# Graph attention and expert layer: three chunk buffers, x rows a chunk earlier, all edge signs on ScalarE

**Trace summary.** One profiled execution on the slowest core, in us unless ns is written; L12 is line 12 of the kernel. 1 busy time (PEld: TensorE's weight loads), 2 busy tenths in 40 slices (PEclk: granted clock), 3 DMA queues, 4 the chain that ended last, 5 costly groups with the idle time before them and its releaser, 6 DMA issues.

```text
span 886.6 us, 32100 instructions
## 1 busy us (share of the span) xinstructions
PE 804.0 (91%) x12515; PEld 748.7 (84%) x12515; DVE 691.2 (78%) x2117; ACT 624.8 (70%) x1017; POOL 108.1 (12%) x251
## 2 busy tenths in 40 slices
PE   1567899999899999958989999999999999999978
PEld 1567899999899999958888898988989889898756
DVE  7589999999899999979895775856758668576643
ACT  3389897988788888867765676675766766667533
POOL 2188202020102021020101000010010100101000
PEclk9679999999999999989999999999999999999979
DMA  6254677777668686540201001010010100101000
GB/s 191 100 165 144 202 236 230 213 244 218 210 211 261 201 254 205 159 134 24 76 11 37 3 14 36 12 35 0 12 35 12 35 0 12 35 0 47 1 13 13
DMA packets 58278, 89.58 MB, mean 101 GB/s; under 512 B 2712, under 2 KB 21696, under 8 KB 58176
## 3 DMA queue, kind: packets, MB, share of 16 engines
q1 hardware_dynamic: 56048, 81.82, 29.8%
q0 software_dynamic: 2128, 6.31, 2.5%
HBM read 83.91 MB, written 4.21 MB: 99 GB/s over the span
## 4 chain that ended last, share of the span: by engine, by line
PE 61%; DVE 17%; ACT 7%; issue 6%; DVEq 3%; DMA 2%; POOLq 2%; POOL 1%; SPq 0%; ACTq 0%
PE bank L1038 35%; PE bank L1158 12%; PE bank L1146 8%; DVE ring L699 4%; DVE z L680 3%; ACT ring L458 2%; DVE v L666 2%; DVE identb L910 1%; PE bank L1067 1%; PE bank L1128 1%; PE bank L1022 1%; ACT xs L469 1%; ACT hT L450 1%; DMA stage<-in_adj 1%; ACT hT L449 1%
## 5 line engine op out<-in xcount | busy, mean ns | idle before, releaser
L1038 PE MATMUL bank<-v,ring 128*128 128x128 f16 x8192 | 544.3, 219 | 46.2 <-DVE ring L699 29.7
L1038 PEld LDWEIGHTS bank<-v,ring 128*128 128x128 bf16 x8192 | 494.3, 98 | 56.5 <-issue 43.0
L458 ACT ACTIVATE ring<-edges,kpow 128x512 bf16<-128x512 int8 (+1 forms) x512 | 350.8, 716 | 101.2 <-PE bank L1038 57.0
L1044 PE MATMUL bank<-sq,ring 128*128 128x6 bf16 x2048 | 284.4, 168 | 0.0
L699 DVE TENSOR_SCALAR ring<-edges,kpow 128x512 bf16<-128x512 int8 (+1 forms) x512 | 229.5, 486 | 27.3 <-PE bank L1038 13.7
L1044 PEld LDWEIGHTS bank<-sq,ring 128*128 128x128 bf16 x2048 | 196.6, 96 | 0.0
L930 DVE SCALAR_TENSOR_TENSOR x<-bank,identb,x 128x128 f32<-128x128 f32 x256 | 72.0, 344 | 81.3 <-PE bank L1158 81.1
L680 DVE TENSOR_SCALAR z<-thr,f 128x512 uint8<-128x512 f32 x256 | 113.6, 485 | 1.0
L1146 PE MATMUL bank<-z,stage 128*128 128x512 f16 x384 | 95.1, 384 | 1.1 <-DVE small L895 0.7
L522 ACT ACTIVATE nat<-bank,bcol,bound 128x512 f32<-128x512 f32 x64 | 46.3, 773 | 47.9 <-PE bank L1146 47.8
L522 ACT ACTIVATE hT<-bank,bcol,bound 128x512 f32<-128x512 f32 x64 | 46.5, 779 | 45.0 <-PE bank L1146 44.9
(11 more groups left out here) (181 smaller groups left out, 596.5 us busy)
## 6 DMA issues: line engine op xcount, KB each, us to landing
stage<-in_adj SPq DMA_DIRECT2D x64, 1024.0 KB, 5.7
edges<-in_x SPq DMA_DIRECT2D x4, 512.0 KB, 6.1
thr<-thr_dram SPq DMA_DIRECT2D x8, 256.0 KB, 5.8
xs<-in_x SPq DMA_DIRECT2D x8, 256.0 KB, 6.0
feat_dram<-xs SPq DMA_DIRECT2D x8, 256.0 KB, 6.1
xs<-in_x POOLq DMA_DIRECT2D x8, 256.0 KB, 3.4
nat<-in_L_gnn_h POOLq DMA_DIRECT2D x8, 256.0 KB, 4.1
nat<-feat_dram POOLq DMA_DIRECT2D x8, 256.0 KB, 4.3
```

The costliest lines, as they stand in the source:

```text
L458: nc.scalar.activation(by_tile(ring[:, 0, (2 * p + q) % 4, :]), by_pair(codes8[:, ds((jt + q) * N + s * W, W)]), ACT.Relu, scale=kpow[:, 0 ...
L1038: mm = nc.tensor.matmul(acc[t][:, g * F:(g + 1) * F], lhs, v[:, g, jt + q, k * F:(k + 1) * F], start=lead and g + k == 0 and (acc is acc2 ...
L1044: mm = nc.tensor.matmul(squares[:, o:o + 6], lhs, sq[:, jt + q, g, :], start=lead and g == 0 and t == 0, stop=False, skip_group_check=True)
```

**Starting point.**

- median of 3 executions: 893.35 us (889.4 to 894.8)
- profiled execution: 888.28 us, span 886.6 us
- granted TensorE clock, mean of the span: 0.966
- TensorE matmul busy: 804.0 us (91%)
- VectorE busy: 691.2 us (78%)
- ScalarE busy: 624.8 us (70%)
- GpSimd busy: 108.1 us (12%)
- loads of adj: 64 of 1024 KB, median 5.7 us from issue to landing

**Computes.**

```python
xn = layernorm(x)
e = leaky_relu(xn @ a[:F] + (xn @ a[F:]).T, 0.2)
U = softmax(where(adj > 0, e, -9e15), axis=1)
prop_u = U @ xn
rowsum = sum(U * 0.5 * U, axis=1)
feat = shrink(mix(xn, 0.5 * prop_u, rowsum, coe), 1e-6)
pu = U @ feat
x = x + mix(feat, pu, rowsum, h0, coe)
x = x + experts(layernorm(x))       # top 2 of 8, hidden width 256, gelu
```

**Patch.** The buffers for chunks of adj become three, the third being the tile `nat`, which the first pass left unused; a chunk's load now waits for the signs of the chunk three before. ScalarE makes the signs of all four row tiles, in two instructions of two row tiles each; VectorE makes none, and the semaphore `gt2_done` goes. SyncE stores the features and loads the x rows one chunk earlier (chunks 2 and 4 in place of 3 and 5). ScalarE scales the four x tiles in pairs 10 and 11, two in each, where it had scaled one in each of pairs 9 to 12.

```diff
-        adjc = stage[:].rearrange("p (c t w) -> p c t w", c=2, t=SB)
+        adjc = [part.rearrange("p (t w) -> p t w", t=SB) for part in (stage[:, 0:2048], stage[:, 2048:4096], nat[:])]
...
         def landed(m):
-            return (m // 2 + 1) * 16
+            return (m // SLOTS + 1) * 16
...
-            load(0)
-            load(1)
+            for m in range(SLOTS):
+                load(m)
...
             for m in range(ALL):
                 s, c = m // CHUNKS, m % CHUNKS
-                if m + 2 < ALL:
+                if m + SLOTS < ALL:
                     sp.wait_ge(gt_done, m + 1)
-                    sp.wait_ge(gt2_done, m + 1)
-                    load(m + 2)
+                    load(m + SLOTS)
                 if c == 2 and s < S - 1:
                     sp.wait_ge(thr_free, s + 1)
                     thresholds(s + 1)
-                if c == 3 and s > 1:
+                if c == 2 and s > 1:
                     store_features(s - 2)
-                if c == 5 and s:
+                if c == 4 and s:
                     rows(s - 1)
...
             def edge_signs(m):        # ScalarE
-                act.wait_ge(adj_in[m % 2], landed(m))
+                act.wait_ge(adj_in[m % SLOTS], landed(m))
                 if m >= 2:
                     act.wait_ge(tp_done, m - 1)
-                nc.scalar.activation(signs[:, m % 2, 0], by_column(adjc[:, m % 2, 0:2]), ACT.Sign)
-                nc.scalar.activation(signs[:, m % 2, 1, 0:1], by_column(adjc[:, m % 2, 2:3]), ACT.Sign).then_inc(gt_done, 1)
+                nc.scalar.activation(signs[:, m % 2, 0], by_column(adjc[m % SLOTS][:, 0:2]), ACT.Sign)
+                nc.scalar.activation(signs[:, m % 2, 1], by_column(adjc[m % SLOTS][:, 2:4]), ACT.Sign).then_inc(gt_done, 1)
...
-                    if s and p == 9:
+                    if s and p == 10:
                         act.wait_ge(xs_in, s * 16)
-                    if s and 9 <= p < 9 + SB:
-                        scale_rows(p - 9)
+                    if s and p in (10, 11):
+                        for t in (0, 1) if p == 10 else (2, 3):
+                            scale_rows(t)
...
-            def edge_signs(m):        # VectorE
-                dve.wait_ge(adj_in[m % 2], landed(m))
-                if m >= 2:
-                    dve.wait_ge(tp_done, m - 1)
-                nc.vector.tensor_scalar(signs[:, m % 2, 1, 1:2], by_column(adjc[:, m % 2, SB - 1:SB]), 0.0, None,
-                                        ALU.is_gt).then_inc(gt2_done, 1)
-
-            edge_signs(0)
-            edge_signs(1)
...
                     m = pair // CP
-                    if p % CP == 0 and m + 2 < ALL:
-                        edge_signs(m + 2)
                     if pair + 1 < S * PAIRS:
                         codes(pair + 1)
...
             def turn(m, c, coded):    # TensorE
                 pe.wait_ge(gt_done, m + 1)
-                pe.wait_ge(gt2_done, m + 1)
```

More of the change, by code:

```diff
@@ L40 @@
 EPS = 1e-5
+SLOTS = 3
 POS, NEG = 129, -128
@@ L157, in program @@
         const_done = sem("const_done")
-        adj_in = [sem("adj_in0"), sem("adj_in1")]
+        adj_in = [sem(f"adj_in{n}") for n in range(SLOTS)]
         ln_done, sq_done = sem("ln_done"), sem("sq_done")
@@ L169, in program @@
         v_done = sem("v_done")
-        gt_done, gt2_done, code_done = sem("gt_done"), sem("gt2_done"), sem("code_done")
+        gt_done, code_done = sem("gt_done"), sem("code_done")
         tp_done, level_done = sem("tp_done"), sem("level_done")
@@ L238, in load @@
             def load(m):
-                sp.dma_start(adjc[:, m % 2], adj_v[:, m // CHUNKS * SB:(m // CHUNKS + 1) * SB, m % CHUNKS, :]
-                             ).then_inc(adj_in[m % 2], 16)
+                sp.dma_start(adjc[m % SLOTS], adj_v[:, m // CHUNKS * SB:(m // CHUNKS + 1) * SB, m % CHUNKS, :]
+                             ).then_inc(adj_in[m % SLOTS], 16)
             def thresholds(s):
@@ L271, in _ @@
                     thresholds(s + 1)
-                if c == 3 and s > 1:
+                if c == 2 and s > 1:
                     store_features(s - 2)
-                if c == 5 and s:
+                if c == 4 and s:
                     rows(s - 1)
             sp.wait_ge(gt_done, ALL)
-            sp.wait_ge(gt2_done, ALL)
             for k in range(2):
```

**Predicted.** In the first pass TensorE was taken as close to the bound, VectorE as setting the first superblock's pace, ScalarE as becoming tight in the other seven; 893.4 - 3 (first superblock) - 4 (other seven) = 886 us, range 877 to 896.

**After the run.** Faster: a run takes 0.88% less time than it did.

| | before | changed |
|---|---|---|
| median of 15 executions each | 893.09 us (889.22 to 894.8) | 883.98 us (882.37 to 887.94) |
| ratio, 95% interval | | 0.9912 (0.9895 to 0.9928) |
| profiled execution, span | 888.28 us, 886.6 us | 887.94 us, 886.3 us |
| VectorE / ScalarE busy | 691.2 / 624.8 us | 673.7 / 648.2 us |
| mean granted clock of that span | 0.966 | 0.960 |

The kernel became faster: 0.9% by the ratio with its interval, 9.1 us or 1.0% by the two medians alone. The profiled execution of the changed kernel is the slowest of its 15, the one of before is faster than all 15 of before, so the two spans are equal; the gain has to be read by stretches.

A forecast was written before the change was run, and what follows sets the result against it.

The forecast's parts named there:

- a change of under 1%: Whole kernel: time within 1% of before, chance 0.48; faster by over 1% 0.40, slower by over 1% 0.12.
- TensorE loses 1.3 us at each superblock boundary, waiting for VectorE: First pass, superblock boundaries: TensorE loses 11 and 18 matmuls, 1.3 us per superblock, waiting for VectorE, 9.76 busy of 10.
- Taking eight signs of 0.42 us from VectorE frees 3.4 us per superblock, and most of the loss goes by that: First pass: VectorE loses eight signs, 3.4 us per superblock; in seven superblocks its 1.3 us boundary loss should mostly go.
- Scaling the rows earlier also keeps VectorE from waiting: First pass, pair 12: earlier scaling of x rows keeps VectorE from waiting for ScalarE; no size given.
- ScalarE becomes the tight engine and gives half of the gain back, 0.6 us left per superblock: Seven later superblocks: ScalarE gets 3.4 us more against 3.7 us of waits; 0.6 us gain each, 4 us for seven.
- The way to the slower side: First pass: ScalarE falls behind beyond four ring slots, 1.5 us lost in each of seven superblocks, 901 us; slower by over 1%: 0.12.
- 3 us come out of the first superblock, where VectorE sets the pace: First superblock: VectorE, busy 57.43 of 60 us, sets the pace and ScalarE has slack, so about 3 us come out.

**Why the time was right and its account only half so.**

The forecast was 886 us from 893.4, range 877 to 896; the measured medians were 883.98 against 893.09 us, a ratio of 0.9912. Time and range held, and a change of under 1% was the case given the highest chance, 0.48. The account of where the gain comes from held only in part.

**The main cause.** The largest single part is the order in which ScalarE scales the x rows. With nothing changed but that (two rows in pair 10 and two in pair 11, in place of one in each of pairs 9 to 12) the kernel took 885.37 us beside 890.58, ratio 0.9940 (0.9917 to 0.9962): 0.6 of the whole change's 0.9 per cent, though its interval allows anything from under a half to nearly all. Before, the last row's scaling sat in ScalarE's stream behind the masks of pair 12, and VectorE, which combines the rows in pair 12, stood waiting for it once in each of six superblocks, 3.8 us together. It stood there at the worst place: just ahead of the superblock boundary, where its extra work for the previous superblock (combining, clamping and the new thresholds) already makes it late for TensorE. With the new order this wait is gone from the first pass. Of the undisturbed stretches from 110 to 210 and 240 to 380 us it is a smaller part: the order alone brings TensorE 59 more matmuls there, 2.7 us, the whole change 132.

**"TensorE loses 1.3 us at each superblock boundary, waiting for VectorE."** Right for the boundary, and in the changed kernel it is gone: 221 and 220 matmuls in the two stretches of 10 us where there had been 210 and 203. But VectorE's share was read only from the second stretch, 9.76 of 10 us. In the first, 170 to 180 us, it was busy 8.91, and in that idle time lies its wait for the scaled row (0.54 us, ending at 170.94): VectorE was late there not by its load alone.

**"Taking eight signs of 0.42 us from VectorE frees 3.4 us per superblock, and most of the loss goes by that."** This step failed as it stands. With the signs moved and nothing else changed the kernel was slower, 897.21 us beside 890.72, ratio 1.0052 (1.0030 to 1.0073). With VectorE's signs made by nobody it came only to 0.9975 (0.9957 to 0.9993). VectorE can be ahead of TensorE by at most the four ring slots. Much of what it saves it spends waiting for a slot (its waits for TensorE went from 3.9 to 15.0 us with its signs left out), and then it still meets the wait for the scaled row. That the relief counts for nothing ahead of that wait is my reading of this; no run separates the signs ahead of it from those behind. Once the order is changed too, the signs' move does take the rest of the boundary loss: 220 matmuls from 180 to 190 us, 205 with the order alone. The Trainium skill (Perfetto Trace Analysis, Identifying the Most-Contended Engine) says to optimize the engine with the highest occupancy first; from 180 to 190 us that was VectorE, busy 9.76 of 10 us against TensorE's 9.38 for matmuls and 9.26 for weight loads. Relieving it alone made the kernel slower or gained a quarter of a per cent, so here the wait in its stream mattered more than its load.

**"Scaling the rows earlier also keeps VectorE from waiting."** Named in one sentence and given no term in the sum. It was the largest term: 5.2 us by the medians when done alone, 2.7 us of it in the undisturbed 240 us.

**"ScalarE becomes the tight engine and gives half of the gain back, 0.6 us left per superblock."** ScalarE did get full, busy 9.55 to 10.00 of 10 us, but it gave nothing back that shows: the 132 more matmuls in 240 us, worth 6.0 us, are 1.0 us per superblock (240 us hold 6.2 of them), about 7 us for seven where 4 us were forecast. From VectorE's first reading of the squares to its eighth, which takes in the stall described below, seven superblocks took 274.3 us against 279.7, though the stall was 2.3 us longer. With signs and order changed and two buffers there were 121 more. The way to the slower side, ScalarE falling behind, was real in another form: the ring slots hid ScalarE's masks, but the last scaled row came later (VectorE waited 10.6 us for it in seven superblocks when only the signs were moved). With two buffers the new order protects the kernel from this; whether three buffers and earlier loads would have done so without it was not run. The forecast's price for the slower way is also added up wrongly: 893.4 us and seven times 1.5 us are 903.9; its 901 us keep the first superblock's gain that it calls lost.

**"3 us come out of the first superblock, where VectorE sets the pace."** Not seen. From TensorE's first sums to VectorE's first reading of the squares before took 104.98 - 52.24 = 52.7 us, in the changed kernel 109.5 - 56.04 = 53.5 us. Its granted clock over 50 to 110 us was 0.90 against 0.96, and the chain that ended last ran through ScalarE's signs, masks and column values until 87 us, where before it had run almost wholly through VectorE and TensorE. But the 3 us didn't come with a better clock either: with VectorE's signs left out it was 103.8 - 51.71 = 52.1 us at 0.95, with signs and order changed and two buffers 105.0 - 52.48 = 52.5 us at 0.95. In the eight profiles it lies between 52.1 and 53.5 us. What else holds the first superblock to that is open. So two errors of opposite sign made the forecast time good, and that is luck: 3 us that didn't come, and about 7 us instead of 4 in the other superblocks, where the order of the scaling had no term of its own.

**The third buffer and the earlier loads.** No cost or gain of theirs is shown by itself. Signs and order with two buffers took 885.35 us, ratio 0.9935 (0.9912 to 0.9958); with the buffers and loads too 0.9912 (0.9895 to 0.9928); the intervals overlap. Without the signs' move they add nothing to the order either, 0.9949 (0.9929 to 0.9969) against 0.9940. The early first load of the third chunk makes no difference: put back late, 883.43 us, ratio 0.9908 (0.9888 to 0.9927).

**What stays open** is how much the signs' move adds to the time once the order is changed. With three buffers it is 0.9912 against 0.9949, 0.4% and about 3.4 us. With two it is 0.9935 against 0.9940, nothing that shows, though TensorE started 62 more matmuls in 240 us, worth 2.8 us. In the profile of signs and order the stall in the middle of the first pass was longer, 5.60 against 3.37 us, and from 220 to 240 us TensorE started 89 matmuls fewer, which is more than those 2.8 us; one profile of each can't tell whether that is so in every execution.

**What to carry to other kernels.**

When an engine at 98% busy looks like the limit, first find the point behind which its lateness is made, and look for a short wait just ahead of it: taking away a wait of 0.5 to 0.9 us, once per superblock, gained 0.6%, taking away 3.4 us of work per superblock and leaving the wait 0.25%. Work that is removed ahead of such a wait, or that would put an engine further ahead than a bounded ring lets it run, can be expected to gain little. When work is moved onto another engine, look at what in that engine's stream is waited for last, and put it ahead of the masks and signs that no one needs yet.

**What the hardware showed that I had not expected.**

In all eight profiles TensorE stands still once between 218 and 232 us, where its loop over pairs of superblocks ends its first round. It stood 3.37 to 3.85 us in the three kernels whose VectorE makes signs throughout, and 5.60 to 6.94 us in the five others; one profile of each kernel, so this is a hint and not shown. TensorE's first matmul behind the stall, with the stall in brackets ("issue" means that the profile shows nothing it waited for), in the changed kernel and in the kernel with the scaling order alone:

```profile
228.44 0.39 PE L1025 MATMUL bank<-v,ring 128*128 128x128 f16 x2 [5.74 <-issue]
```

```profile
224.52 0.39 PE L1039 MATMUL bank<-v,ring 128*128 128x128 f16 x2 [3.37 <-DVE ring L700]
```

Behind the stall the granted clock is down for a while. The changed kernel from 220 to 240 us:

```profile
220.00:230.00 10.00, 4.26 (x79) 4.14 (x76) 5.78 (x15) 5.35 (x7) 0.85 (x4) 0.77 0.90 296
230.00:240.00 10.00, 10.00 (x197) 10.00 (x195) 6.95 (x18) 6.74 (x10) 3.28 (x14) 0.88 0.17 40
```

A granted clock of 0.77 and 0.88 of full speed means part of each stretch at 1.2 GHz, after TensorE had stood still; 79 + 197 matmuls in 20 us instead of 440 are 7.4 us lost, while the kernel before had 101 + 220 there, 5.4 us lost. The Trainium skill (Advanced Engine Details and Errata, Control Flow Timing) gives a compare-and-branch about 108 ns; the stall here is over 30 times that, so that figure doesn't account for it, and no run here shows what does.
